# An adaLN transformer block on one core: the last batch's side work spread anew, the second stage's steps in another order

**Trace summary.** One profiled execution on the slowest core, in us unless ns is written; L12 is line 12 of the kernel. 1 busy time (PEld: TensorE's weight loads), 2 busy tenths in 40 slices (PEclk: granted clock), 3 DMA queues, 4 the chain that ended last, 5 costly groups with the idle time before them and its releaser, 6 DMA issues.

```text
span 566.8 us, 12796 instructions
## 1 busy us (share of the span) xinstructions
PE 523.6 (92%) x4556; PEld 367.1 (65%) x4556; DVE 455.6 (80%) x1495; ACT 311.4 (55%) x611; POOL 199.9 (35%) x392
## 2 busy tenths in 40 slices
PE   2788899999999999999999999999999988999995
PEld 0477675666767567667666676754545676878884
DVE  4757889889987988998998888797664789789754
ACT  6601467667666766765767666575664362324140
POOL 2257134432322623232262322226445771322200
PEclk9978799999999999999999999997589998999999
DMA  8722454772763848548285594586675631406122
GB/s 274 267 91 95 74 61 63 145 111 56 102 84 52 113 123 108 74 62 114 51 107 74 66 120 70 81 153 153 240 258 115 199 111 45 138 5 157 11 75 75
DMA packets 46869, 61.96 MB, mean 109 GB/s; under 512 B 9012, under 2 KB 24692, under 8 KB 46806
## 3 DMA queue, kind: packets, MB, share of 16 engines
q1 hardware_dynamic: 42742, 49.34, 47.3%
q0 software_dynamic: 4064, 11.80, 6.0%
HBM read 26.91 MB, written 8.66 MB: 63 GB/s over the span
## 4 chain that ended last, share of the span: by engine, by line
PE 68%; DVE 9%; issue 4%; ACT 3%; POOL 2%; DMA 2%; SPq 1%; ACTq 0%; DVEq 0%
PE bank L490 13%; PE bank L469 12%; PE bank L1099 12%; PE bank L494 8%; PE bank L413 8%; PE bank L429 7%; PE bank L480 3%; DVE bank L703 2%; ACT PR L657 2%; DMA KS<-KE 1%; PE bank L1092 1%; PE bank L452 1%; SPq L947 1%; PE bank L1145 1%; POOL PR L822 1%
## 5 line engine op out<-in xcount | busy, mean ns | idle before, releaser
L703 DVE CUSTOM_DVE_ANT_0 bank<-bank,tri 128x512 f32<-128x512 f32 (+3 forms) x512 | 241.4, 511 | 43.6 <-PE bank L413 39.4
L657 ACT ACTIVATE PR<-bank 128x512 f32<-128x512 f32 (+1 forms) x384 | 192.0, 528 | 81.3 <-PE bank L429 77.7
L822 POOL TENSOR_SCALAR_AFFINE_SELECT PR<-PR 128x256 f32<-128x256 f32 x256 | 98.1, 419 | 244.9 <-ACT PR L657 244.9
L413 PE MATMUL bank<-KS,QS 48*128 48x512 f32 (+3 forms) x512 | 144.1, 345 | 7.2 <-DVE MB L703 3.5
L429 PE MATMUL bank<-QS,KS 50*128 50x512 f32 (+3 forms) x512 | 138.8, 356 | 2.2 <-ACT PR L657 2.0
L490 PE MATMUL bank<-HT,WQ 64*128 64x512 f32 (+1 forms) x372 | 110.9, 408 | 2.5 <-DVE HT L1610 2.3
L490 PE MATMUL bank<-HT,WK 64*128 64x512 f32 (+1 forms) x372 | 109.8, 406 | 0.0
L413 PEld LDWEIGHTS bank<-KS,QS 48*128 48x128 f32 x512 | 90.1, 195 | 27.8 <-issue 13.0
L429 PEld LDWEIGHTS bank<-QS,KS 50*128 50x128 f32 x512 | 82.9, 191 | 16.7 <-ACT PR L657 10.1
L469 PE MATMUL bank<-PR,V 128*17 128x512 f32 (+3 forms) x1024 | 85.3, 453 | 0.0
L490 PEld LDWEIGHTS bank<-HT,WQ 64*128 64x128 f32 (+1 forms) x372 | 63.2, 190 | 13.8 <-PE bank L490 4.1
(11 more groups left out here) (139 smaller groups left out, 576.2 us busy)
## 6 DMA issues: line engine op xcount, KB each, us to landing
QS<-QE SPq DMA_DIRECT2D x84, 128.0 KB, 4.5
KS<-KE SPq DMA_DIRECT2D x84, 128.0 KB, 6.8
ao_dram<-AO SPq DMA_DIRECT2D x16, 256.0 KB, 3.5
AON<-ao_dram POOLq DMA_DIRECT2D x4, 1024.0 KB, 6.5
wm_late<-in_wmod POOLq DMA_DIRECT2D x8, 512.0 KB, 7.5
X<-in_x SPq DMA_DIRECT2D x16, 256.0 KB, 4.3
out<-T SPq DMA_DIRECT2D x16, 256.0 KB, 2.1
XH<-in_x SPq DMA_DIRECT2D x3, 1024.0 KB, 7.2
```

What stands on the lines that cost most here:

```text
L413: mm = nc.tensor.matmul(MX[ring_bank[entry]][:, off:off + n], QS[rows(h, 48), f, j, qb * 128:(qb + 1) * 128], KS[rows(h, 48), f, j, 0:n], ...
L657: nc.scalar.activation(PR[:, gi, 2 * h + jj, FILL_OFF[s]:FILL_OFF[s] + n], ST[h][:, 0:n], ACT.Exp, scale=HD ** -0.5).then_inc(s_ex[h], 1)
L703: last = nc.vector.tensor_tensor_reduce(out=bank_[:, off:off + n], in0=bank_[:, off:off + n], in1=tri[:, L - n:L], scale=1.0, scalar=NEG, ...
L822: last = nc.gpsimd.affine_select(out=part, in_=part, compare_op=ALU.is_ge, fill=0.0, base=0, pattern=[[0, 2], [1, 128]], channel_multiplie ...
```

**Old kernel.**

- time, median of 3 runs: 565.98 us (563.87 to 569.62)
- profiled execution, own time / span: 568.53 / 566.8 us
- PE busy: 523.6 us (92%)
- PE weight loads: 367.1 us (65%)
- DVE busy: 455.6 us (80%)
- ACT busy: 311.4 us (55%)
- POOL busy: 199.9 us (35%)
- PE's share of the chain of waits: 68%
- DVE's share of the chain of waits: 9%

**Task.**

```python
# x: (4, 512, 512); 32 heads of 16; everything float32
mod = (silu(c) @ wmod).reshape(4, 6, 1, 512)
sa, ca, ga, sb, cb, gb = (mod[:, i] for i in range(6))
ga, gb = (sign(g) * max(abs(g), 0.25) for g in (ga, gb))
h = layernorm(x) * (1 + ca) + sa
q, k, v = h @ Wq.T + bq, h @ Wk.T + bk, h @ Wv.T + bv        # split into heads
x = x + ga * (softmax(causal(q @ k.T / 4)) @ v @ Wo.T + bo)
h = layernorm(x) * (1 + cb) + sb
lora = sum over 4 experts e of alpha[e] * 2 * (h @ A[e].T @ B[e].T)   # alpha: softmax of a router over h
x = x + gb * (h @ W_base.T + b_base + lora)
```

**Change tried.** In the first stage's last batch the `v` and `q`/`k` pairs, the singles and the gates get other slots, and the loads of the output and modulation weights are issued in unit 1, slot 7, in place of unit 2, slot 0. The base weights land in the tile XH2 in the last unit and are split there, the low part by DVE in place of POOL. In the second stage the base products of batch 0 stand between pairs of transposed tiles, `W 1 2` stands between `X` tiles, and DVE's last two normalisations of a batch are a step of their own (`N`). `SPLIT` only moves the slot from which the last batch's tables hold. The arithmetic is the same.

```diff
-SPLIT = 8
+SPLIT = 4
...
-UNIT_FILLS = ((0, 6, 12, 16), (0, 6, 10, 16))
-LAST = {1: {4: ("t", (0, 0)), 5: ("t", (0, 1)), 6: ("t", (0, 2)), 8: ("t", (0, 3))},
-        2: {5: ("t", (1, 0)), 6: ("t", (1, 1)), 7: ("m", 2), 8: ("m", 3), 10: ("t", (1, 2)), 11: ("t", (1, 3))},
+UNIT_FILLS = ((0, 6, 12, 16), (0, 4, 9, 16))
+LAST = {1: {8: ("t", (0, 0)), 10: ("t", (0, 1)), 11: ("t", (0, 2))},
+        2: {0: ("t", (0, 3)), 4: ("m", 2), 5: ("t", (1, 0)), 6: ("m", 3), 8: ("t", (1, 1)), 10: ("t", (1, 2)),
+            11: ("t", (1, 3))},
         3: {1: ("m", 4), 2: ("m", 5)}}
+LAST_V = (1, 2, (4, 5, 6))
...
-    if last and u:
+    if last and u > 1:
         return []
     groups = []
-    for n, (vh, tt, slots) in enumerate(V_PAIRS[u]):
+    for n, (vh, tt, slots) in enumerate((V_PAIRS[0][:1], (LAST_V,))[u] if last else V_PAIRS[u]):
         groups.append(((("v", (vh, tt)), ("v", (vh, tt + 1))), 2 * n, spread([(k, h) for k in slots for h in range(2)])))
+    if last:
+        return groups if u else groups + [((("q", FT - 1), ("k", FT - 1)), 2,
+                                           spread([(k, h) for k in (6, 8, 10, 11) for h in range(2)]))]
...
-        raw_wb = sb("raw_wb", [128, KT, D], F32, pbs)
+        wb_pad = sb("wb_pad", [128, KT, D], F32, pbs)
+        raw_wb = XH2
...
+            if final and k == 5:
+                pe_step(pe, ("M", 0))
...
+        def dve_late(dve, kt):
+
+            dve.wait_ge(s_wbh, kt + 1)
+            nc.vector.tensor_tensor(WB[1][:, kt, :], raw_wb[:, kt, :], WB[0][:, kt, :].bitcast(F32), ALU.subtract)\
+                .then_inc(s_wbl, 1)
...
-            if last and o == 2 and 3 <= k < 3 + KT:
-                act_late(act, 0, k - 3)
+            if last and LATE.get((o, k)) is not None:
+                act_late(act, 0, LATE[o, k])
+            for kt in ACT_WB[k] if final else ():
+                act_late(act, 1, kt)
...
+            for kt in DVE_WB[k] if final else ():
+                dve_late(dve, kt)
...
-            if last and (o, k) == (2, 0):
+            if last and (o, k) == (1, 7):
                 wait_rows(pool, b, 3)
                 for half in range(2):
                     load_late(pool, 0, half)
-            if last and (o, k) in ((2, 0), (2, 9)):
-                cols = 2 * (1 + k // 9) * D
-                if k:
+            if last and (o, k) in ((1, 7), (2, 7)):
+                cols = 2 * o * D
+                if o == 2:
                     pool.wait_ge(s_pj, late_fill("m", 3) + 1)
                 for kt in range(KT):
                     pool.dma_start(wm_late[:, kt, :], wmod[kt * 128:(kt + 1) * 128, cols:cols + 2 * D])\
                         .then_inc(s_wml[kt], 16)
-            if last and (o, k) == (2, 10):
+            if last and (o, k) == (2, 6):
...
+                sp.wait_ge(s_pj, late_fill("m", 5) + 1)
+                for half in range(2):
+                    load_late(sp, 1, half)
...
+        LATE = {(1, 11): 0, (2, 0): 1, (2, 1): 2, (2, 2): 3}
...
+        ACT_WB = ((),) * 8 + ((0,), (1,), (2, 3), ())
+        DVE_WB = ((),) * 9 + ((0,), (1, 2, 3), ())
+        STEPS = [("X", 0, 0), ("X", 0, 1), ("W", 1, 2), ("X", 0, 2), ("X", 0, 3), ("W", 1, 3), ("T", 2, 0),
+                 ("ZT", 0), ("L", 0), ("T", 2, 1), ("ZN", 0), ("F", 0, 0), ("F", 0, 1), ("ZS", 0), ("T", 2, 2), ("FL", 0, 0),
+                 ("FL", 0, 1), ("T", 2, 3), ("F", 0, 2), ("FL", 0, 2), ("X", 1, 0), ("F", 0, 3), ("FL", 0, 3), ("X", 1, 1),
+                 ("X", 1, 2)]
+        for n in range(1, B):
+            tiles = [("T", n + 2, kt) for kt in range(KT)] if n + 2 < B else []
+            tiles += [("X", n + 1, kt) for kt in range(KT)] if n + 1 < B else []
+            cuts = (0, 2, 2, 4, 6, 8) if n + 2 < B else (0, 0, 0, 2, 4, 4)
+            t = [tiles[a:c] for a, c in zip(cuts, cuts[1:])]
+            if n < B - 1:
+                STEPS += [("W", n + 1, 0)] + [("X", 1, 3)] * (n == 1) + [("W", n + 1, 1), ("ZT", n), ("W", n + 1, 2),
+                                                                        ("ZN", n), ("W", n + 1, 3)]
+                STEPS += [("F", n, 0)] + t[0] + [("ZS", n), ("F", n, 1)]
+                STEPS += [("FL", n, 0), ("FL", n, 1)] + t[2]
+                STEPS += [("F", n, 2), ("FL", n, 2)] + t[3] + [("F", n, 3), ("FL", n, 3)] + t[4]
+            else:
                 STEPS += [("ZT", n), ("F", n, 0), ("ZN", n), ("F", n, 1), ("ZS", n), ("F", n, 2), ("FL", n, 0),
                           ("FL", n, 1), ("FL", n, 2), ("F", n, 3), ("FL", n, 3)]
-                continue
-            tiles = [("T", n + 2, kt) for kt in range(KT)] if n + 2 < B else []
-            tiles += [("X", n + 1, kt) for kt in range(KT)]
-            cuts = (0, 2, 3, 5, 7, 8) if n == 0 else (0, 2, 2, 4, 6, 8) if n + 2 < B else (0, 0, 0, 2, 4, 4)
-            t = [tiles[a:c] for a, c in zip(cuts, cuts[1:])]
-            if n == 0:
-                STEPS += w[1] + [("ZT", n)] + t[0] + [("ZN", n), ("F", n, 0), ("F", n, 1), ("ZS", n)] + t[1]
-            else:
-                STEPS += w[0] + w[1] + [("ZT", n)] + w[2] + [("ZN", n)] + w[3]
-                STEPS += [("F", n, 0)] + t[0] + [("ZS", n), ("F", n, 1)]
-            STEPS += [("FL", n, 0), ("FL", n, 1)] + t[2]
-            STEPS += [("F", n, 2), ("FL", n, 2)] + t[3] + [("F", n, 3), ("FL", n, 3)] + t[4]
         TILES = [s for s in STEPS if s[0] in "TX"]
         TB, YW, ZB, ZN = bank[0:2], bank[6:8], bank[2], bank[3]
         YF = [bank[4 + i % 2] for i in range(B * QB - 2)] + YW
 
-        def tiles_first(steps):
+        def rows_first(steps):
+
 
             steps = list(steps)
-            steps.insert(steps.index(("X", 0, 1)) + 1, ("W", 1, 1))
-            steps.remove(("W", 1, 3))
-            steps.insert(steps.index(("ZN", 0)) + 1, ("W", 1, 3))
-            steps.remove(("L", 0))
-            steps.insert(steps.index(("ZT", 0)) + 1, ("L", 0))
-            return steps
+            for n in range(2, B):
+                steps.insert(steps.index(("W", n, QB - 1)) + 1, ("N", n))
+            start = [("W", 1, 1), ("X", 0, 0), ("X", 0, 1), ("L", 0), ("X", 0, 2), ("X", 0, 3), ("T", 2, 0), ("W", 1, 2),
+                     ("T", 2, 1), ("ZN", 0), ("W", 1, 3), ("T", 2, 2), ("FL", 0, 0), ("N", 1)]
+            return start + [step for step in steps if step not in start]
...
-                if tt == QB - 1:
-                    ln_normalise(i - 1)
-                    ln_normalise(i)
+            if kind == "N":
+                for tt in (QB - 2, QB - 1):
+                    ln_normalise(QB * n + tt)
...
-            for kt in range(KT):
-                act_late(act, 1, kt)
...
-            for kt in range(KT):
-                pool_late(pool, 1, kt)
```

More of the change, by code:

```diff
@@ L73, in late_fill @@
         if (kind, arg) in singles.values():
-            return fill_base(o, True) + FILLS_B * (B - 1) + list(singles.values()).index((kind, arg))
+            return fill_base(o, True) + FILLS_B * (B - 1) + 2 * (o == 1) + list(singles.values()).index((kind, arg))
 def unit_of(oo, arg):
@@ L114, in pair_groups, with pair_number @@
     return groups
-def pair_number(kinds, o):
+def pair_number(kinds, o, last):
     kind, arg = kinds[0]
+    if last and 0 <= o < 2:
+        return (0, 2)[o] + 4 + (kind == "q")
     if o < 0:
@@ L147, in singles_at @@
     if last and o >= 1:
-        return [(*LAST[o][k], list(LAST[o]).index(k))] if k in LAST[o] else []
+        return [(*LAST[o][k], 2 * (o == 1) + list(LAST[o]).index(k))] if k in LAST[o] else []
     return []
@@ L346, in adaln_block_kernel @@
         s_lh, s_ll = sem("s_lh"), sem("s_ll")
+        s_wbh, s_wbl = sem("s_wbh"), sem("s_wbl")
         s_ath = sem("s_ath")
@@ L464, in pe_pv @@
                 for n in range(2):
-                    pe.wait_ge(s_pjf[n], at(b, 10, 10 * bb + (FILLS_0 - 2) // 2 + (0 if f < 2 else 3)))
+                    pe.wait_ge(s_pjf[n], at(b, 10, 10 * bb + (FILLS_0 - 2) // 2 + (0 if f < 2 else 4 if b + bb == B - 1 else 3)))
             for i in blocks:
@@ L529, in pe_singles, with pe_pair_step @@
                 pe_single(pe, b, kind, arg, fill_base(o, last) + offset)
-        def pe_pair_step(pe, b, kinds, oo, fill, n):
+        def pe_pair_step(pe, b, kinds, oo, fill, n, last=False):
             if n == 0:
@@ L539, in pe_pair_step @@
             if n == PAIR_STEPS // 2:
-                pe.wait_ge(s_half, at(b, 16, 2 * pair_number(kinds, oo) + 2))
+                pe.wait_ge(s_half, at(b, 16, 2 * pair_number(kinds, oo, last) + 2))
             early, p = n < PAIR_STEPS // 2, n % (PAIR_STEPS // 2)
@@ L554, in pe_steps @@
             for kinds, oo, fill, n in steps_at(o, k, half, last):
-                pe_pair_step(pe, b, kinds, oo, fill, n)
+                pe_pair_step(pe, b, kinds, oo, fill, n, last)
         def pe_visit(pe, b, o, k, final, first):
@@ L636, in act_late @@
                 act.wait_ge(s_rawl[2 * w + kt // 2], 16)
-            nc.scalar.activation((WO, WB)[w][0][:, kt, :], (raw_wo, raw_wb)[w][:, kt, :], ACT.Copy).then_inc(s_lh, 1)
```

(47 more changed lines are left out.)

**Forecast.** It took PE and DVE to limit the last batch in turns, with PE idle at the seam; -2 (moved pairs) - 1 (half clock) - 2.5 (seam) + 0.5 (split) = -5 us, to 561.0 us, in 8 of 10 cases 556.0 to 567.0.

**After the run.** New time over old: 1.0083, so slower.

The changed kernel takes 570.26 us (median of 10 runs, 564.90 to 571.91), the kernel before 566.14 us in the same comparison (10 runs, 563.82 to 569.62). The ratio is 1.0083, with a 95% interval of 1.0057 to 1.0108: slower by 0.8%, or about 4 us. Its profiled execution took 570.25 us, with a span of 568.5 us.

What follows compares the result with a forecast made beforehand.

Steps and rivals of the forecast that it cites:

- The step that failed first: Last batch of attention, unit 0: the whole q/k pair ends earlier, removing PE's 0.70 us wait; within a 2 us gain.
- The second v pair, moved from unit 0 to unit 1: Last batch: the pair leaves a PE-limited stretch for a DVE-limited one; 2 us gain together with the q/k wait.
- The half clock, "later and somewhat shorter": Last batch: PE's thin stretch is moved, not filled, so the half clock comes later and somewhat shorter; 1 us gain.
- The seam to the second stage: Between stages: 2.5 of PE's 4.1 us idle come back; the base weights' split on DVE may hand back 0.5 us.
- The contention of POOL with DVE: At the seam: POOL's base-weight split slows two DVE subtractions to 3.51 us from 1.29; 2.2 us are contention.
- The strongest way to the other side: Last batch: PE's thin stretch draws 15 us more half clock, costing 7 us, about 569 us; no separate chance given.

**Why the prediction was wrong.**

It said 561.0 us, within 556 to 567; measured were 570.26 us, slower than before by 0.8%.

**The main cause.** Two changes of order on engines other than PE made the kernel slower. First, in the last batch of attention, ending the q/k pair of unit 3 earlier put its twelve transfers (7.9 us of SyncE's issuing) ahead of the two small ones that carry the row maxima: PE stood 6.36 us for them, where it had not waited at all. With only the order of issue turned round the time was 567.45 us, by its ratio to the kernel before 0.7% less. Second, at the seam to the second stage, DVE's cast of the LoRA rows fell into a stretch in which POOL works without a break: it took 4.00 us in place of 0.41, PE stood 1.98 us behind it, and the clock was 0.70 and 0.62 in 465 to 475 us where it had been 1.00. With only that cast moved the time was 567.60 us, 0.6% less. With both moved it was 565.59 us, ratio 0.9964 to the kernel before (0.9929 to 0.9999): within the intervals the two account for the whole loss.

**The step that failed first: "the q/k pair, now whole in unit 0, ends earlier, so the wait for its rows (0.70 us) goes".** The rows did leave earlier, SyncE beginning at 365.17 in place of 373.41 us. But the prediction looked only at what waits for these rows, and not at what stands behind them in the same queue. The kernel before issues the maxima at 370.47 us, 2.9 us ahead of the rows; that order was the thing to read. In the changed kernel they went at 373.12 us, 5.5 us after ACT had them ready, and took 6.82 us to land. The step was put at a gain; it brought a stall of 6.36 us.

**The second v pair, moved from unit 0 to unit 1, put at 2 us together with that wait.** With the maxima issued first and the cast moved, the stretch from unit 0, slot 1, to unit 1, slot 7 (three halves of a unit), takes 35.9 us in place of 36.5: 0.6 us. The half unit that the pair leaves did not get shorter (12.20 against 12.11 us); the q/k pair is now whole in it. With the maxima first and ACT's copies of the output weights late again, the new spread still took 565.63 us where the old one, with the same second stage, took 563.15 us on the same chip. In the new spread POOL stands for those same rows before it may issue the bulk loads (8.55 us), and PE stands 3.57 us for POOL's mask behind them; that this is what the 2.5 us are made of is argued from the trace, not shown by a run.

**The half clock, "later and somewhat shorter", 1 us.** It came earlier, not later, and it was much shorter: the clock was 0.82 in 375 to 380 us, within the stall, and 0.50 in 380 to 385 us, then 1.00 from 385 to 415 us, where the kernel before had 0.50 from 390 to 405 us. The two half units after the stall took 22.3 us in place of 27.9. That is 5.6 us in place of the 1 us put down for it, but it came only with a half unit that was 7.7 us longer. In each of the six profiles without that stall (the kernel before and five variants), the clock was at or near half for some 10 to 20 us somewhere in 365 to 410 us. What sets it off was not isolated. The Trainium skill describes in "TensorE: Matmul & The Clock Gate", section "HAM oscillation — how this bites in real kernels", that waits for transfers bring the clock down and the work after them starts slow; the changed kernel fits that for the 5 us behind its stall, while in the kernel before the long period followed a stretch with PE busy 4.17 of 5 us and waits of at most 0.7 us.

**The seam to the second stage, put at -2.5 + 0.5 = -2 us.** Filling PE's gaps worked: the windows at 455 and 475 us went from 2.88 and 3.04 us busy to 5.00 (with products of the output projection) and 4.66 (with base products). From unit 3, slot 1, to the end the kernel nevertheless took 2.4 us more (141.4 against 139.0). With the cast moved it took 138.0 to 138.4 us in four kernels of five; in the fifth, 140.6, as the clock fell to 0.74 behind another wait for DVE. So the net term of -2 us was +2.4 us in the changed kernel, and without the slow cast it was -0.6 to -1.0 us by these profiles, one of each kernel. The contention of POOL with DVE that the prediction saw (3.51 us for two subtractions) did not go with the base weights' split: POOL also adds residuals there, and it is then another operation of DVE that is slow, the cast in the changed kernel, two H subtractions (3.80 us) with the cast moved. With both repairs, putting the split back to POOL made no difference that could be measured (564.89 against 565.59 us).

**The strongest way to the other side** was named as a longer half clock, about 569 us. The time was near that by luck: the half clock was shorter and not longer, and no wait behind a queue was among the rivals.

**What to carry to other kernels.**

When work is moved earlier, read each in-order queue that its results pass through, not only what waits for them: bulk transfers that become ready one slot sooner can overtake a small urgent one, and any engine that waits for them (to issue a load, to copy it) keeps its own later work from others. A DVE operation that POOL's work can hold up, as it did this cast and the H subtractions, is best placed by POOL's timeline; taking away one of POOL's jobs helps only if nothing else of POOL's takes its place. A stall can hide the next two: here its removal brought out a wait of ACT for the output weights (3.84 us), and that one's removal a wait of PE for POOL (3.57 us).

**What the runs showed of the hardware.**

- SyncE needs about 0.64 us to issue each of these transfers, the two of 8 KB as well as the twelve of 128 KB (1.26 us for two, 3.8 us for six; at times six took longer, up to 5.1 us).
- Taking away a stall of PE of 6.36 us gained 2.8 us by the medians and 3.9 us by the ratios, and not 6.4. In ten executions of one kernel the longest is 2 to 7 us above the shortest. A part of that goes with the half clock: one half unit with the same program there took 16.54 us in one kernel's profile (0.50 in 395 to 405 us, 0.66 in 405 to 410) and 12.45 us in another's (0.50 in 395 to 400, then 0.99 and 1.00).
- A cast of 98x512 that takes 0.41 us took 4.00 us (3.97 us with only the order of issue changed) beside POOL's additions, longer than any one of these (1.30 us): it ended only after the last of several. Two H subtractions took 3.80 us there in place of 1.29 us.
